# Mamba-2 block with a mixture-of-experts FFN on one core: D times x moved onto the PE, the z gate read straight from PSUM, and a reordered scan loop

## The chip, the core and the metric

The program runs on one core of a Trainium2 chip. A core has four compute engines with instruction streams of their own: PE (the tensor engine, which is the only one that writes PSUM by matmul), DVE (vector), ACT (scalar, with function tables that have to be loaded), POOL (gpsimd), and SP, which here only issues DMAs. Each engine takes its instructions in the order of its program and stops at the first one whose semaphore has not been reached. The metric is the device time of one execution in microseconds (us).

## The reference

The input is `u` of 8 sequences x 1024 tokens x 128 features. Two residual layers follow each other; the change is in the first.

```python
x = x + layernorm(attn(layernorm(x)))      # the first: a Mamba-2 (SSD) block
x = x + layernorm(ffn(layernorm(x)))       # the second: 8 experts, top 2, plus a shared one

# attn, per sequence: INTER = 256 = 4 heads x 64, state size 128
z, xBC, dt = split(u @ in_proj_w)          # 256, 512 and 4 columns
xBC = silu(causal_conv1d(xBC, conv_w, conv_b))          # 4 taps
x, Bm, Cm = split(xBC)                     # 256, 128, 128
dt = softplus(dt + dt_bias)
y = ssd(x, dt, A, Bm, Cm) + D_param * x    # D_param: one number per head
g = y * silu(z)                            # the z gate
g = g * rsqrt(mean(g * g) + EPS) * norm_w
return g @ out_proj_w
```

## The kernel before

**Tiling.** A tile is 128 tokens. A sequence has 8 tiles (`TPS`), a group (`MT`) is 4 of them (512 tokens), so a sequence has two halves. Features lie on partitions: `xbc[:, par, c, :]` holds the four 128-feature parts of xBC for one sequence (c = 0 and 1 are x, 2 is B, 3 is C), `zs` holds silu(z), `gbuf` holds y and then g, 2 x 128 features by 1024 tokens. The scan runs tile by tile, and its chunk is a tile.

**The loop.** `FIRST` prepares sequence 0. Then `emit(n)` runs for n = 0 to 6: it scans sequence n, projects and convolves sequence n + 1, and finishes the output of the sequence before. I call one such round a pass. All five engines walk through the same hand-written list `STEPS` (line 229), and each emits its own part of a step. What stands early in the list is early on every engine that has a part in the step. `LAST` (line 262) is the hand-written list for the scan of sequence 7, with FFN steps between, and `PAIR` runs the FFN. In the first pass (n = 0) the steps that belong to the previous sequence's second half, as `('outproj', 1)`, `('chain', 1)` and `('newton', 1)`, are left out.

**The steps**, with what each engine does in them (k is the tile or the half):

- `job`: PE projects one 128-feature part of the next sequence into the pair of banks `proj` (L1360, four matmul instructions); ACT reads it, either as `a0` with scale and bias into `xbc` (L616) or as silu into `zs` (L620, jobs of z). There is one pair, so a job waits until the previous part has been read: by the three `conv` steps on DVE (L1032) or by the z read.
- `silu`: ACT, in place in `xbc` (L624). Silu and Exp are in different tables; a change costs an `ACT_TABLE_LOAD`.
- `exp`: PE makes the exponents of the decay matrix (L1306, L1307), ACT takes Exp into `LE[:, k, 1, :]` (L605). Steps 4 to 7 are for this sequence, 8 to 11 for the next.
- `chunk`: PE transposes x and B and makes the scores in `sx_bank` (L1314 to L1320); DVE makes `Xdt` (L1013) and multiplies scores into `LE` (L1020, called m below); ACT copies `Btok` (L609); POOL decays the state (`Sd`, L774), multiplies C into `LE` (L804, called ch) and makes `Xw` (L811), in this order.
- `upd`: PE makes the state update in the bank `apart` (L1326), DVE adds it to `Sd` as the new `St` (L999). It waits for POOL's `Sd` of the next chunk. In the scan of sequence 7 the update goes to `ys_bank[:, 256:512]` instead (L1333).
- `state`: PE makes y of the tile in `ys_bank[:, 0:256]`: for each half c of the features and each of its two heads a matmul with `Xdt` and one with `St`, each 64 columns of the array wide (L1342). DVE adds D times x to it and writes `gbuf` (L1046, two instructions). `y_done` counts tiles, and the next `state` on PE waits for it.
- `gate` (0 or 1): DVE multiplies a half of `gbuf` by `zs` (L1054). `g_done` counts halves.
- `square`, `sum`, `ms`, `outproj`, `chain`, `newton`, `apply`, `x1`, `back`, `logits`: the rest of a half. ACT squares (L630), POOL sums (L818), PE takes the mean (L1379) and projects (L1371), DVE gathers the statistics (`chain`, L925 to L937), POOL does 13 small linked instructions of a Newton iteration and then normalises four tiles into `xn_tile` (`newton`, L852 to L830), ACT scales (`apply`, L644), POOL adds (`x1`, L837), PE transposes back (L1390) and makes the router's logits (L1397).

An fp32 matmul of the program is two MATMUL instructions in the trace.

Of the kernel before, what the change touches and what calls it, by code (L numbers as in the profile page):

```python
# [5 lines left out]
def ssd_moe_block(nc, dram, out):  # L6
# [40 lines left out]
    with ExitStack() as ctx:  # L47
        def sb(name, shape, dt=f32):
            return ctx.enter_context(nc.sbuf_tensor(name, shape, dt))
# [167 lines left out]
        def wait(eng, name, value):  # L217
# [13 lines left out]
            ('chunk', 0), ('exp', 4), ('conv', 0),  # L231
            ('chunk', 1), ('conv', 1), ('state', 0), ('conv', 2), ('square', 1), ('sum', 1), ('upd', 0),
            ('outproj', 1), ('exp', 5),
            ('chunk', 2), ('ms', 1), ('exp', 6), ('chain', 1), ('job', 1), ('conv', 3), ('upd', 1), ('state', 1),
            ('conv', 4), ('conv', 5), ('exp', 7), ('exp', 8), ('newton', 1),
# [2 lines left out]
            ('chunk', 5), ('exp', 9), ('upd', 4), ('sum', 0), ('conv', 7), ('state', 4), ('outproj', 0), ('conv', 8),
            ('ms', 0), ('chain', 0), ('job', 3),
            ('chunk', 6), ('exp', 10), ('conv', 9), ('silu', 1), ('conv', 10), ('logits', 0), ('upd', 5), ('exp', 11),  # L240
            ('newton', 0), ('apply', 0), ('state', 5), ('conv', 11),
            ('chunk', 7), ('silu', 3), ('state', 6), ('upd', 6), ('back', 1), ('job', 5), ('silu', 2), ('state', 7),
            ('gate', 1), ('logits', 1), ('x1', 0),
# [1270 lines left out]
```

## Time and profile before

| | |
|---|---|
| median of 3 runs | 612.13 us (611.88 to 613.03) |
| profiled execution, own time | 611.26 us |
| its span | 609.4 us, so 1.86 us lie around it |
| PE, PEld, DVE, ACT, POOL busy | 81, 57, 73, 59, 57% of the span |
| granted clock of the tensor engine, mean | 0.944 of full speed |
| instructions | 10669 |

How to read it: the shares are averages over stages that differ. The prologue ends at about 88 us, the seven passes at about 399 us, the scan of sequence 7 with its FFN steps at about 470 us, and the FFN alone fills the rest. Which engine ends a wait has to be read inside a pass. The time around the span is taken as fixed.

### The profile page before, as it was taken

The page shows a single profiled execution, that of the slowest core. Times are in us where ns is not written, and L with a number is a line of the kernel's source. Part 1 is how long each engine was busy: PE and PEld are TensorE (multiplying, and loading weights), DVE is VectorE, ACT ScalarE, POOL GpSimd, SP SyncE. Part 2 cuts the span into 40 slices and gives each one's busy share as a digit, 9 for nine tenths or more (in the row PEclk, how much of TensorE's full clock was granted, in tenths as well). Part 3 has the DMA queues.
Part 4 walks back from the last instruction along what each step waited for, and adds up shares of the span by engine and source line. Part 5 has one row for each costly group of instructions (what it writes and reads, how often), then busy time and mean ns, then how long its engine had stood idle before and what let it go on. Part 6 is the DMA issues. An engine that isn't in the chain of part 4 may idle for free.

```text
span 609.4 us, 10669 instructions
## 1 busy us (share of the span) xinstructions
PE 496.2 (81%) x3297; PEld 348.2 (57%) x3326; DVE 446.0 (73%) x1311; ACT 362.0 (59%) x612; POOL 349.3 (57%) x797
## 2 busy tenths in 40 slices
PE   0788337978988988888888898878996899999993
PEld 0567114645665665665665665655765577767773
DVE  5782508878978978978978978965873777777655
ACT  0774555495685685685776776763343666556651
POOL 2856004557667667657757757748666355565444
PEclk9997559999999999999999999985996999999997
DMA  9500030120120220121121021020503656755641
GB/s 249 120 2 6 13 135 2 53 89 2 72 88 3 70 89 6 67 89 31 42 88 55 19 89 53 19 87 29 134 18 83 139 136 158 175 149 140 146 119 52
DMA packets 43666, 47.49 MB, mean 78 GB/s; under 512 B 7403, under 2 KB 25884, under 8 KB 43611
## 3 DMA queue, kind: packets, MB, share of 16 engines
q1 hardware_dynamic: 42363, 46.35, 27.6%
q10 hardware_dynamic: 1248, 0.48, 0.3%
q8 instruction: 27, 0.44, 0.3%
q14 instruction: 28, 0.23, 0.1%
HBM read 37.73 MB, written 4.78 MB: 70 GB/s over the span
## 4 chain that ended last, share of the span: by engine, by line
PE 33%; DVE 24%; POOL 15%; issue 12%; ACT 12%; DMA 3%; SPq 1%; DVEq 0%; POOLq 0%; ACTq 0%
PE proj L1360 9%; DVE xbc L1032 7%; PE proj L1414 6%; PE ys_bank L1441 4%; DVE st L925 3%; PE sx_bank L1441 3%; POOL xn_tile L830 3%; DVE LE L1020 3%; PE ys_bank L1342 2%; POOL LE L804 2%; ACT on L644 2%; ACT xbc L616 2%; DVE gbuf L1046 2%; DVE mv L928 1%; DVE Xdt L1013 1%
## 5 line engine op out<-in xcount | busy, mean ns | idle before, releaser
L1032 DVE SCALAR_TENSOR_TENSOR xbc<-proj,cw,xbc 128x1021 f32<-128x1021 f32 (+2 forms) x90 | 114.9, 1277 | 14.4 <-ACT xbc L616 13.2
L1360 PE MATMUL proj<-xT_all,w_in 128*128 128x512 f32 x180 | 91.8, 635 | 10.8 <-DVE xbc L1032 8.0
L811 POOL TENSOR_TENSOR Xw<-Xdt,dec_all 128x256 f32<-128x256 f32 x56 | 34.5, 615 | 108.2 <-DVE Xdt L1013 108.0
L681 ACT ACTIVATE exp_bank<-proj,b 128x512 f32<-128x512 f32 x64 | 42.4, 663 | 50.7 <-PE proj L1414 39.6
L804 POOL TENSOR_TENSOR LE<-LE,xbc 128x512 f32<-128x512 f32 x56 | 71.4, 1274 | 0.0
L1414 PE MATMUL proj<-xT_all,w 128*128 128x512 f32 x128 | 64.7, 605 | 1.8 <-ACT exp_bank L681 1.7
L616 ACT ACTIVATE xbc<-proj,cb,cw 128x1024 f32<-128x1024 f32 x30 | 36.2, 1206 | 49.7 <-PE proj L1360 49.7
L1046 DVE SCALAR_TENSOR_TENSOR gbuf<-xbc,dskip,ys_bank 128x128 f32<-128x128 f32 x128 | 38.3, 340 | 30.4 <-PE ys_bank L1342 30.4
L1342 PE MATMUL ys_bank<-LE,Xdt 128*64 128x128 f32 x512 | 52.8, 290 | 8.3 <-POOL LE L804 4.2
L1360 PEld LDWEIGHTS proj<-xT_all,w_in 128*128 128x128 f32 x180 | 32.2, 199 | 39.3 <-issue 23.5
L605 ACT ACTIVATE LE<-exp_bank 128x512 f32<-128x512 f32 x64 | 38.2, 597 | 23.5 <-PE exp_bank L1307 22.7
L1013 DVE TENSOR_TENSOR Xdt<-sx_bank,dt_all 128x256 f32<-128x256 f32 x64 | 26.7, 417 | 31.1 <-PE sx_bank L1316 30.8
L1342 PEld LDWEIGHTS ys_bank<-LE,Xdt 128*64 128x64 f32 x512 | 29.5, 138 | 32.7 <-issue 24.1
L1342 PE MATMUL ys_bank<-LE,St 128*64 128x128 f32 x448 | 44.9, 278 | 0.0
L1020 DVE TENSOR_TENSOR LE<-LE,sx_bank 128x512 f32<-128x512 f32 x64 | 43.3, 676 | 0.0
L1441 PEld LDWEIGHTS sx_bank<-w,LE 128*128 128x128 f32 x240 | 31.5, 199 | 11.1 <-issue 11.1
L774 POOL TENSOR_TENSOR Sd<-St,tot_all 128x256 f32<-128x256 f32 x48 | 29.6, 617 | 13.6 <-DVE St L996 10.1
L1441 PEld LDWEIGHTS ys_bank<-w,xbc 128*128 128x128 f32 x224 | 28.8, 192 | 10.8 <-issue 7.6
L1441 PE MATMUL sx_bank<-w,LE 128*128 128x128 f32 x240 | 34.4, 288 | 0.1
L624 ACT ACTIVATE xbc<-xbc 128x1024 f32<-128x1024 f32 x32 | 33.7, 1056 | 0.2
L1371 PE MATMUL tail_bank<-w_out,gbuf 128*128 128x128 f32 x256 | 33.0, 283 | 0.2 <-DVE gbuf L1054 0.2
L1371 PEld LDWEIGHTS tail_bank<-w_out,gbuf 128*128 128x128 f32 x256 | 31.4, 197 | 2.3 <-issue 1.7
(212 smaller groups left out, 1235.9 us busy)
## 6 DMA issues: line engine op xcount, KB each, us to landing
LE<-e_rows SPq DMA_DIRECT2D x8, 1024.0 KB, 5.5
zs<-gates SPq DMA_DIRECT2D x16, 512.0 KB, 6.0
LE<-gates SPq DMA_DIRECT2D x16, 512.0 KB, 6.9
LE<-e_rows SPq DMA_DIRECT2D x8, 768.0 KB, 4.2
x_all<-in_u SPq DMA_DIRECT2D x16, 256.0 KB, 5.9
x_all<-on SPq DMA_DIRECT2D x16, 256.0 KB, 4.3
out_dram<-LE SPq DMA_DIRECT2D x15, 256.0 KB, 2.4
csl<-cs_rows SPq DMA_DIRECT2D x48, 4.0 KB
```

The costliest lines, as they stand in the source:

```text
L605: nc.scalar.activation(LE[:, k % TPS, 1, :], exp_bank[:, 0, :], ACT.Exp).then_inc(S["exp_done"], 1)
L616: nc.scalar.activation(xbc[:, 1 - par, c, :], seq_cols[pair_of(s, k)], ACT.Identity, scale=cw[:, c, NTAP:KC], bias=cb[:, c:c + 1]).then_in ...
L681: nc.scalar.activation(hbuf[j % 2], src[:, :], ACT.Gelu, bias=b1[:, j:j + 1]).then_inc(S["gelu_done"], 1)
L804: nc.gpsimd.tensor_tensor(e, e, xbc[:, par, NCONV - 1, tile_of(k)].unsqueeze(1) .to_broadcast([P, H, P]), ALU.mult).then_inc(S["ch_done"], 1)
L1020: nc.vector.tensor_tensor(m, m, sx_bank[:, 0:P].unsqueeze(1).to_broadcast([P, H, P]), ALU.mult).then_inc(S["m_done"], 1)
L1032: nc.vector.scalar_tensor_tensor(y, seq_cols[pair_of(s, JOBS.index(c))][:, 0:SEQ - late], cw[:, c, i:i + 1], y, ALU.mult, ALU.add).then_in ...
L1046: last = nc.vector.scalar_tensor_tensor(gbuf[:, c, tile_of(k)], xbc[:, par, c, tile_of(k)], dskip[:, c:c + 1], ys_bank[:, c * P:(c + 1) * ...
L1342: last = mm(ys_bank[a * HD:(a + 1) * HD, c * P:(c + 1) * P], lhs, LE[:, k, 1 - part, h * P:(h + 1) * P], start=(part == 0), stop=(part == ...
L1360: last = mm(seq_pair[pair_of(s, k)][:, m, :], w_in[:, col:col + P], xT_all[:, at:at + MW], start=True, stop=True)
L1371: last = mm(tail_bank[:, t * D:(t + 1) * D], gbuf[:, c, at:at + P], w_out[:, c, :], start=(c == 0), stop=(c == 1))
L1414: last = mm(bank[:, :], w1[:, j * P:(j + 1) * P], src, start=True, stop=True)
L1441: mm(o, hg[q][j][:, tile_of(t)], w2[:, j, :], start=(j == 0), stop=False)
```

## The change

D times x goes to the PE. A constant `skip` is made on POOL in the prologue: the identity with D on its diagonal, one for each half of the features (two more instructions in `casts`, so the PE waits for 9 instead of 7). In each `state` step the PE starts each half c of `ys_bank` with a matmul of `skip` and x over the full array, and the heads' matmuls add to it. DVE's part of `state` is then one instruction, PSUM times `zs` into `gbuf`. The `gate` step is gone, and `g_done` with it; those who waited for a half by `g_done` now wait for its four tiles by `y_done`. `zs` must be ready before tile 0.

`STEPS` has a new order. `LAST` loses its two gates and keeps its order otherwise. `FIRST` and `PAIR` are as before.

```diff
             ('job', 0),
...
-            ('chunk', 3), ('silu', 0), ('state', 2), ('upd', 2), ('job', 4), ('state', 3), ('apply', 1), ('gate', 0),
-            ('chunk', 4), ('job', 2), ('upd', 3), ('square', 0), ('x1', 1), ('back', 0), ('conv', 6),
...
+            ('chunk', 3), ('upd', 2), ('exp', 8), ('silu', 0), ('apply', 1), ('state', 2), ('job', 4),
+            ('chunk', 4), ('state', 3), ('job', 2), ('back', 0), ('upd', 3), ('square', 0), ('x1', 1), ('exp', 9),
...
+                    nc.gpsimd.tensor_scalar(skip[:, c, :], ident[:, :], dskip[:, c:c + 1], None, ALU.mult
+                                            ).then_inc(S["consts_cast"], 1)
...
-                        for c in range(2):
-                            last = nc.vector.scalar_tensor_tensor(
-                                gbuf[:, c, tile_of(k)], xbc[:, par, c, tile_of(k)], dskip[:, c:c + 1],
-                                ys_bank[:, c * P:(c + 1) * P], ALU.mult, ALU.add)
-                        last.then_inc(S["y_done"], 1)
-                    elif what == "gate":
                         if k == 0:
                             dve.wait_ge(S["z_done"], (s + 1) * (NJOB - NCONV))
-                        dve.wait_ge(S["y_done"], s * TPS + (k + 1) * MT)
-                        nc.vector.tensor_tensor(gbuf[:, :, half_of(k)], gbuf[:, :, half_of(k)],
-                                                zs[:, par, :, half_of(k)], ALU.mult).then_inc(S["g_done"], 1)
+                        nc.vector.tensor_tensor(gbuf[:, :, tile_of(k)], ys_bank[:, 0:INTER].rearrange("p (c l) -> p c l", c=2),
+                                                zs[:, par, :, tile_of(k)], ALU.mult).then_inc(S["y_done"], 1)
...
                         for c in range(2):
+                            mm(ys_bank[:, c * P:(c + 1) * P], skip[:, c, :], xbc[:, par, c, tile_of(k)], start=True, stop=False)
                             for part in range(2 if k else 1):
                                 for a in range(2):
                                     h = 2 * c + a
                                     lhs = (Xdt[:, k % 2, :] if part == 0 else St[:, (k - 1) % 2, :])[:, h * HD:(h + 1) * HD]
                                     last = mm(ys_bank[a * HD:(a + 1) * HD, c * P:(c + 1) * P], lhs,
-                                              LE[:, k, 1 - part, h * P:(h + 1) * P], start=(part == 0),
+                                              LE[:, k, 1 - part, h * P:(h + 1) * P], start=False,
                                               stop=(part == 1 or not k))
```

**First place: PE, the middle of a pass**, from `('state', 3)` on. Before (the four L1342 rows are the state, L1314 to L1320 the chunk, L1360 `('job', 2)`, L1326 `('upd', 3)`, L1390 `('back', 0)`):

```order
L1342 MATMUL ys_bank<-LE,Xdt 64x128 x2
L1342 MATMUL ys_bank<-LE,St 64x128 x2
L1342 MATMUL ys_bank<-LE,Xdt 64x128 x2
L1342 MATMUL ys_bank<-LE,St 64x128 x2
L1314 MATMUL sx_bank<-ident,xbc 128x128
L1315 MATMUL sx_bank<-ident,xbc 128x128
L1316 MATMUL sx_bank<-xbc 128x128
L1320 MATMUL bt_bank<-ident,xbc 128x128
L1360 MATMUL proj<-xT_all,w_in 128x512 x2
L1326 MATMUL exp_bank<-Xw,Btok 128x256
L1390 MATMUL tail_bank<-ident,xn_tile 128x128 x4
```

Of the changed kernel, from the same state on (its lines are 3 or 4 lower; L1334 is the new matmul):

```order
L1334 MATMUL ys_bank<-xbc,skip 128x128
L1339 MATMUL ys_bank<-LE,Xdt 64x128 x2
L1339 MATMUL ys_bank<-LE,St 64x128 x2
L1334 MATMUL ys_bank<-xbc,skip 128x128
L1339 MATMUL ys_bank<-LE,Xdt 64x128 x2
L1339 MATMUL ys_bank<-LE,St 64x128 x2
L1357 MATMUL proj<-xT_all,w_in 128x512 x2
L1387 MATMUL tail_bank<-ident,xn_tile 128x128 x4
L1322 MATMUL exp_bank<-Xw,Btok 128x256
L1302 MATMUL exp_bank<-csr,csl 128x512
```

The state has two full-width matmuls more, one ahead of each pair of heads. Chunk 4 has moved ahead of the state, and the back transposes ahead of the update.

**Second place: DVE, from the third `St` to the second chain of a pass**, `('upd', 3)` to `('chain', 0)`. Before:

```order
L999 TENSOR_TENSOR St<-exp_bank,Sd 128x256
L1032 SCALAR_TENSOR_TENSOR xbc<-proj,cw,xbc 128x1021
L1013 TENSOR_TENSOR Xdt<-sx_bank,dt_all 128x256
L1020 TENSOR_TENSOR LE<-LE,sx_bank 128x512
L999 TENSOR_TENSOR St<-exp_bank,Sd 128x256
L1032 SCALAR_TENSOR_TENSOR xbc<-proj,cw,xbc 128x1022
L1046 SCALAR_TENSOR_TENSOR gbuf<-xbc,dskip,ys_bank 128x128 x2
L1032 SCALAR_TENSOR_TENSOR xbc<-proj,cw,xbc 128x1023
L925 BN_STATS st6<-tail_bank 128x6 x4
```

Of the changed kernel:

```order
L1002 TENSOR_TENSOR St<-exp_bank,Sd 128x256
L1035 SCALAR_TENSOR_TENSOR xbc<-proj,cw,xbc 128x1021
L1016 TENSOR_TENSOR Xdt<-sx_bank,dt_all 128x256
L1023 TENSOR_TENSOR LE<-LE,sx_bank 128x512
L1035 SCALAR_TENSOR_TENSOR xbc<-proj,cw,xbc 128x1022
L1002 TENSOR_TENSOR St<-exp_bank,Sd 128x256
L1035 SCALAR_TENSOR_TENSOR xbc<-proj,cw,xbc 128x1023
L1050 TENSOR_TENSOR gbuf<-ys_bank,zs 128x2x128
L928 BN_STATS st6<-tail_bank 128x6 x4
```

The pair of L1046 has become the single L1050, which now stands behind the third tap; the rest is the same work.

**Third place: ACT, the last third of a pass**, from exp step 10 (before) or 11 (after) on. Before:

```order
L605 ACTIVATE LE<-exp_bank 128x512
L624 ACT_TABLE_LOAD
L624 ACTIVATE xbc<-xbc 128x1024
L655 ACTIVATE logits<-bt_bank 128x32
L605 ACT_TABLE_LOAD
L605 ACTIVATE LE<-exp_bank 128x512
L644 ACTIVATE on<-tail_bank,shift,rst 128x128 x4
L609 ACTIVATE Btok<-bt_bank 128x128
L624 ACT_TABLE_LOAD
L624 ACTIVATE xbc<-xbc 128x1024
```

Of the changed kernel:

```order
L606 ACTIVATE LE<-exp_bank 128x512
L625 ACT_TABLE_LOAD
L625 ACTIVATE xbc<-xbc 128x1024 x2
L656 ACTIVATE logits<-bt_bank 128x32
L645 ACTIVATE on<-tail_bank,shift,rst 128x128 x4
L610 ACTIVATE Btok<-bt_bank 128x128
L625 ACTIVATE xbc<-xbc 128x1024
L621 ACTIVATE zs<-proj 128x1024
```

In this third of a pass the exps stand ahead of the silus, with one table load in place of three; over a whole pass there are four in place of six. The silu of part 2, which stood behind the z read at the end of a pass, now stands ahead of the logits.

## Rows read from the trace of the kernel before

**Rows 1.** Windows: busy us (instructions) of each engine; clock; first pass, fifth pass, last scan

```profile
88.17:131.39 43.22, 34.72 (x237) 21.66 (x238) 33.11 (x66) 25.84 (x38) 21.56 (x35) 0.97 0.10 39
265.42:310.09 44.67, 38.60 (x285) 26.66 (x288) 37.66 (x98) 31.08 (x49) 29.94 (x58) 1.00 0.17 55
399.40:470.00 70.60, 57.67 (x378) 43.45 (x379) 48.12 (x164) 28.15 (x61) 45.52 (x103) 0.81 0.25 68
```

**Rows 2.** Timeline of PE in the fifth pass: start us, us, engine, line

```profile
269.63 0.66 PE L1342 MATMUL ys_bank<-LE,Xdt 128*64 128x128 f32 x8
270.22 0.70 PE L1326 MATMUL exp_bank<-Xw,Btok 128*128 128x256 f32 x2
270.76 1.95 PE L1371 MATMUL tail_bank<-w_out,gbuf 128*128 128x128 f32 x16
272.54 0.38 PE L1306 MATMUL exp_bank<-csr,csl 128*128 128x512 bf16 x1
...
285.80 0.44 PE L1342 MATMUL ys_bank<-LE,Xdt 128*64 128x128 f32 x4 [0.69 <-POOL LE L804]
...
287.43 1.88 PE L1360 MATMUL proj<-xT_all,w_in 128*128 128x512 f32 x4
289.14 0.59 PE L1326 MATMUL exp_bank<-Xw,Btok 128*128 128x256 f32 x2
...
290.01 0.29 PE L1314 MATMUL sx_bank<-ident,xbc 128*128 128x128 f32 x1
...
308.14 0.44 PE L1342 MATMUL ys_bank<-LE,Xdt 128*64 128x128 f32 x4
...
309.17 1.06 PE L1397 MATMUL bt_bank<-w_gate,xT_all 128*128 128x8 f32 x8
```

**Rows 3.** Timeline of DVE in the fifth pass

```profile
275.07 0.88 DVE L925 BATCH_NORM_STATS2 st<-tail_bank 128x6 f32<-128x128 f32 x4
...
290.59 1.28 DVE L1032 SCALAR_TENSOR_TENSOR xbc<-proj,cw,xbc 128x1021 f32<-128x1021 f32 x1 [0.33 <-ACT xbc L616]
...
295.94 0.88 DVE L925 BATCH_NORM_STATS2 st<-tail_bank 128x6 f32<-128x128 f32 x4
...
302.71 0.42 DVE L999 TENSOR_TENSOR St<-exp_bank,Sd 128x256 f32<-128x256 f32 x1
303.04 0.60 DVE L1046 SCALAR_TENSOR_TENSOR gbuf<-xbc,dskip,ys_bank 128x128 f32<-128x128 f32 x2
303.55 1.28 DVE L1032 SCALAR_TENSOR_TENSOR xbc<-proj,cw,xbc 128x1023 f32<-128x1023 f32 x1
```

**Rows 4.** Timeline of POOL in the fifth pass

```profile
284.26 1.27 POOL L804 TENSOR_TENSOR LE<-LE,xbc 128x512 f32<-128x512 f32 x1
...
300.34 0.20 POOL L852 TENSOR_TENSOR pn_a<-nt_y 128x8 f32<-128x8 f32 x1
...
306.17 1.28 POOL L804 TENSOR_TENSOR LE<-LE,xbc 128x512 f32<-128x512 f32 x1
```

**Rows 5.** Groups by line (shape, count, busy us, mean ns)

```profile
L1371 PEld LDWEIGHTS tail_bank<-w_out,gbuf 128*128 128x128 f32 x256 | 31.4, 197 | 2.3 <-issue 1.7
...
L1054 DVE TENSOR_TENSOR gbuf<-gbuf,zs 128x1024 f32<-128x1024 f32 x16 | 20.2, 1265 | 1.4 <-DVE gbuf L1046 0.5
```

**Rows 6.** Timeline of ACT at the end of the first pass

```profile
130.33 1.01 ACT L620 ACTIVATE zs<-proj 128x1024 f32<-128x1024 f32 x1
```

**Rows 7.** Windows of the last scan, all engines

```profile
412.00:425.00 13.00, 10.45 (x53) 7.16 (x54) 7.31 (x37) 4.34 (x10) 10.24 (x25) 0.50 0.02 5
425.00:452.00 27.00, 26.56 (x217) 20.52 (x216) 19.58 (x67) 10.61 (x23) 17.70 (x31) 0.99 0.40 99
```

**Rows 8.** Timelines of PE and of DVE in the last scan

```profile
399.99 0.33 PE L1314 MATMUL sx_bank<-ident,xbc 128*128 128x128 f32 x1 [0.43 <-ACT xbc L624]
...
451.42 2.05 PE L1371 MATMUL tail_bank<-w_out,gbuf 128*128 128x128 f32 x16 [0.19 <-DVE gbuf L1054]
...
454.33 0.88 DVE L925 BATCH_NORM_STATS2 st<-tail_bank 128x6 f32<-128x128 f32 x4
```

More of the change, by code:

```diff
@@ L79, in ssd_moe_block @@
         dskip = sb("dskip", [P, 2])
+        skip = sb("skip", [P, 2, P])
         ident = sb("ident", [P, P])
@@ L201, in ssd_moe_block @@
             xdt_done m_done ch_done xw_done sd_done c_done u_done s_ready y_done
-            g_done sq_done sqs_done ms_done ms_read out_done chained newton on_done x1_done xn3_done
+            sq_done sqs_done ms_done ms_read out_done chained newton on_done x1_done xn3_done
             tr_done xft_done lg_done lg_read route route_exp compared kept weighed gtt_done gt_done gd_out f1_done
@@ L230, in ssd_moe_block @@
             ('job', 0),
[L231 to L235, printed above, removed]
-            ('chunk', 3), ('silu', 0), ('state', 2), ('upd', 2), ('job', 4), ('state', 3), ('apply', 1), ('gate', 0),
-            ('chunk', 4), ('job', 2), ('upd', 3), ('square', 0), ('x1', 1), ('back', 0), ('conv', 6),
[L238 to L243, printed above, removed]
+            ('chunk', 0), ('conv', 0),
+            ('chunk', 1), ('conv', 1), ('conv', 2), ('square', 1), ('state', 0), ('exp', 4), ('sum', 1), ('upd', 0),
+            ('outproj', 1),
+            ('chunk', 2), ('exp', 5), ('ms', 1), ('exp', 6), ('chain', 1), ('job', 1), ('upd', 1), ('exp', 7),
+            ('conv', 3), ('state', 1), ('newton', 1), ('conv', 4), ('conv', 5),
+            ('chunk', 3), ('upd', 2), ('exp', 8), ('silu', 0), ('apply', 1), ('state', 2), ('job', 4),
+            ('chunk', 4), ('state', 3), ('job', 2), ('back', 0), ('upd', 3), ('square', 0), ('x1', 1), ('exp', 9),
+            ('conv', 6),
+            ('chunk', 5), ('conv', 7), ('upd', 4), ('conv', 8), ('sum', 0), ('outproj', 0), ('state', 4), ('ms', 0),
+            ('chain', 0), ('exp', 10), ('job', 3),
+            ('chunk', 6), ('exp', 11), ('conv', 9), ('silu', 1), ('state', 5), ('silu', 2), ('upd', 5), ('conv', 10),
+            ('logits', 0), ('conv', 11), ('state', 6), ('newton', 0), ('upd', 6), ('apply', 0),
+            ('chunk', 7), ('x1', 0), ('silu', 3), ('job', 5), ('back', 1), ('state', 7), ('logits', 1),
         ]
@@ L269, in ssd_moe_block @@
             ('back', 0), ('x1', 1),
-            ('chunk', 4), ('compare', 1, 0, 0), ('gate', 0), ('first', 0, 0, 2), ('square', 0), ('logits', 0),
+            ('chunk', 4), ('compare', 1, 0, 0), ('first', 0, 0, 2), ('square', 0), ('logits', 0),
             ('gated', 0, 0, 0), ('gated', 0, 0, 1), ('first', 0, 0, 3), ('state', 4), ('keep', 1, 0, 0),
@@ L276, in ssd_moe_block @@
             ('chunk', 7), ('second', 0, 0, 2), ('first', 0, 1, 0), ('state', 6), ('second', 0, 0, 3), ('apply', 0),
-            ('stats', 0, 0, 0), ('x1', 0), ('first', 0, 1, 1), ('back', 1), ('state', 7), ('gate', 1),
+            ('stats', 0, 0, 0), ('x1', 0), ('first', 0, 1, 1), ('back', 1), ('state', 7),
             ('first', 0, 1, 2), ('logits', 1), ('tail', 0), ('tail', 1), ('gated', 0, 1, 0), ('reduce', 1, 0, 0),
@@ L308, in ssd_moe_block @@
         WHEN = {
-            "chunk": "s", "state": "s", "upd": "s", "gate": "s", "silu": "p", "conv": "p", "sizes": "p", "job": "p",
+            "chunk": "s", "state": "s", "upd": "s", "silu": "p", "conv": "p", "sizes": "p", "job": "p",
             "stats": "p", "coefs": "p", "norm": "p", "turn": "p", "dt": "p", "casts": "p",
@@ L510, in gates_in @@
                 else:
-                    sp.wait_ge(S["g_done"], 2 * (NSEQ - 1))
+                    sp.wait_ge(S["y_done"], TPS * (NSEQ - 1))
                 of_q = of_pair(i).rearrange("(q j a t) l -> q a j (t l)", q=2, a=2, t=MT)
@@ L618, in emit @@
                         else:
-                            wait(act, "g_done", s * 2)
+                            wait(act, "y_done", s * TPS)
                             nc.scalar.activation(zs[:, 1 - par, c - NCONV, :], seq_cols[pair_of(s, k)], ACT.Silu
@@ L627, in emit @@
                         g = (s - k) * 2 + k
-                        act.wait_ge(S["g_done"], g + 1)
+                        act.wait_ge(S["y_done"], (g + 1) * MT)
                         wait(act, "ms_done", g)
@@ L1263, in sizes @@
                 if k == 4:
-                    pe.wait_ge(S["consts_cast"], 7)
+                    pe.wait_ge(S["consts_cast"], 9)
                     pe.wait_ge(S["fixed_in"], 16 * (TPS + 1))
@@ L1365, in emit @@
                         g = (s - k) * 2 + k
-                        pe.wait_ge(S["g_done"], g + 1)
+                        pe.wait_ge(S["y_done"], (g + 1) * MT)
                         wait(pe, "xft_done", g - 1)
```

## The prediction

> **What bounds the kernel now.** I read the windows first. The seven passes take half of the span, and in the fifth no engine is full: PE works 38.6 of 44.67 us, DVE 37.7, ACT 31.1, POOL 29.9, at full clock [rows 1]. So a wait chain sets the length of a pass. The chain of waits repeats from the second pass to the seventh (44.65 to 44.8 us apart); its pieces are named here with the timelines that show their starts [rows 2 to 4]. It begins with the pass at 265.42 [rows 1] and runs:
>
> - A: job 0 and chunk 0 on PE, then DVE in its own order (m, three taps, chunk 1, state 0, the first `St`, chunk 2) to the start of the first chain at 275.07: 9.65 us.
> - B: chain, then POOL's Newton steps, its normalisation, `Sd` and ch (ended 285.53 [rows 4]), then PE's state 3 at 285.80: 10.73.
> - C: state 3, chunk 4 and job 2 on PE, then ACT's a0, then the tap of DVE at 290.59: 4.79.
> - D: DVE alone up to the second chain at 295.94: 5.35.
> - E: chain, chunk 6 on DVE, `Xw` and the start of Newton on POOL at 300.34: 4.40.
> - F: Newton, normalisation, `Sd` and ch, ended 307.45 [rows 4]; state 7 starts at 308.14: 7.80.
> - G: state 7 and logits on PE to 310.09: 1.95.
>
> Sum 44.67. POOL's Newton chain is on the path twice; DVE's gates are not in A to G, because behind each of them PE or POOL is waited for.
>
> **The cost of a state on PE.** Outproj's sixteen full-width instructions, each with weights of its own, start 272.54 - 270.76 = 1.78 us before the next group [rows 2], 0.111 apart. `skip` is the same shape; two matmuls are four instructions, 0.445. A state of 8 narrow instructions lasts 270.22 - 269.63 = 0.59 and one of 16 lasts 309.17 - 308.14 = 1.03 [rows 2]. Eight cost 0.44, so 0.15 is left over for going from full width to narrow and back. Now each state does this twice. I take **0.60 per state**: 0.445 + 0.15. The bound below is 0.445. For the bound above: the weight load of that shape lasts 0.197 [rows 5]; four of them quite uncovered would add 0.79, so 1.39. Outproj hides all its loads, and the narrow matmuls' loads are hidden too, hence 0.60 and no more.
>
> The Trainium skill (TensorEngine Tiling (Array Packing), Key Properties) says that changing the tiling mode drains the engine. By that rule alone the change is doubtful, since it doubles the changes of mode; counted without it, a pass of eight states would gain 1.2 us of PE time over my sum. The trace agrees that there is a price: 0.15 for in and out.
>
> So PE gets 8 x 0.60 = 4.8 us per pass, 43.4 of 44.67. DVE loses in each state 0.51 - 0.33 = 0.18 (the pair's start to the next tap, and the time that an `St` of the same 128x256 shape from PSUM takes [rows 3]; the new instruction is unseen, bound 0 and 0.25 saved) and two gates of 1.27 [rows 5]: 1.4 + 2.5 = 3.9. ACT loses two table loads. POOL gets two small instructions in the prologue, where it idles.
>
> **The pass anew.** I follow A to G in the new order, by hand.
>
> - A: state 0 is shorter by 0.18. But outproj now precedes chunk 2 on PE and state 0 is longer there, and DVE's chunk 2 then waits about 0.07 for it: 9.54.
> - B: unchanged, 10.73. PE's chunk 4 comes before state 3 now and fits ahead of ch.
> - C: state 3 is 1.63, job 2 1.71, back and update together 0.87 (289.14 to 290.01 [rows 2]), 0.3 until the result is out, and `St` on DVE 0.33: 4.85. Chunk 4 (0.6) has left, which pays for state and back.
> - D: same work, less 0.18: 5.17. State 4 on PE is done 0.6 earlier than DVE asks for it.
> - E: 4.40; chunk 6 on PE is ready 0.7 early.
> - F: before, PE's job 5 kept state 7 until 308.14, 0.42 after ch could have released it with the 0.27 seen at 285.80. In the new order `back` and job 5 are done 0.5 before. So 7.11 + 0.27 = 7.38.
> - G: 1.95 + 0.60 = 2.55.
>
> Sum 44.62, **0.05 less per pass, 0.3 in six.** PE's reserves (0.5 to 0.8 at four places) are what the new order lives on; the DVE time saved becomes waiting.
>
> **The first pass** has no first chain, and its end waited for ACT: the z read at 130.33 stands behind two silus and a table load [rows 6], and the pass takes 43.22 [rows 1]. The new order has that load behind it. On DVE gate 0 and four shorter states bring the taps forward: by the same walk the second chain starts 29.0 us into the pass, job 5 ends at 38.8 and state 7 at 40.4. That is **2.8 less** (at least 1.2, if ACT still ends it; at most 3.5).
>
> **The last scan** begins at 399.99, 0.43 late because of a silu [rows 8]; that silu is now done earlier: **-0.5**. Then PE matters. From 412 to 425 the granted clock is 0.50, that is 1.2 GHz, after PE had stood idle; there the skip matmuls cost double, 1.1 per state, for states 1 and 2. The matmul after state 2 falls behind the rise and gets 0.8 of that back, so PE is 0.9 late at state 3. From 425 to 452 PE is busy 26.56 of 27.00 [rows 7], with no reserve: five states more cost 3.0. So the last outproj moves from 451.42 by 3.8 and its end is about 457.1. The missing gate 1 (1.2) doesn't help it. The last chain waited for DVE's own reductions until 454.33 [rows 8], which hides 1.1: **+2.7** for all that follows (between +0.5 and +4.5). The FFN after it is as before.
>
> Sum: -0.3 - 2.8 - 0.5 + 2.7 = -0.9 on the profiled execution's 611.26, thus 610.4. Its median of runs stands 0.87 higher, 612.13, so the forecast for the median is **611.2**. A measurement of this kernel tells about 0.2% (1.2 us) from no change.
>
> **The rivals.**
>
> *PE becomes the bound (slower).* The price of a state weighs much: each 0.1 costs 0.2 in a pass (state 3 and state 7 lie on the path), 1.2 in six, 0.2 in the first and 0.7 or more in the last scan, so 2.1. From 0.65 on the forecast turns to slower than before; at 0.80 the kernel takes 615.4, and beyond 0.80 PE's reserves of 0.5 are gone and it goes up by 8 x 6 x 0.1 per 0.1: 0.90 gives about 620. For it: a narrow matmul has never stood right behind a full one inside a state, and weight loads of 0.197 have to slip between [rows 5]. Against it: the 0.15 left over [rows 2] already holds one such change in each direction. Chance 0.27.
>
> *The change of width costs nothing in the middle (faster).* Then a state costs 0.445: 0.155 less, 3.2 us by the same factor: 608.0. Against it stand the two blocks of 8 and 16. Chance 0.10.
>
> *The last scan stays at full clock (faster).* The PE idles between state 0 and the mean of half 1, and the clock has fallen by 412 [rows 7]. The skip matmuls of states 7 and 0 fill part of those gaps. Without the fall PE is some 1.7 less late: 609.5. Against it: the gap is POOL's sum, which the change doesn't shorten. Chance 0.15. The Trainium skill (TensorE: Matmul & The Clock Gate, the table of why this matters) says that idle gaps between bursts bring the clock down and steady work keeps it up; by that rule this rival is possible, and the trace agrees in the fall at 412.
>
> The forecast itself, with every term in its bounds, holds 0.48, between 608.7 and 613.5.
>
> **How the numbers follow.** 611.2 is the likeliest case. To the range belong the two faster cases down to 607 and the slower one up to a price of 0.80: **607.0 to 616.0**. Faster by over 0.2%, below 610.9: half of the forecast's case less a little (0.21) and most of the two faster ones (0.21), 0.42. Slower, above 613.35: 0.25 and a little of the forecast's case, 0.29. Within: 0.29.
>
> **What would show it.** In the profile after: (1) a state of 16 + 4 instructions lasts about 1.63 and the four skip instructions are 0.111 apart; (2) DVE's new instruction has about 0.42 mean and DVE's busy time falls by some 31; (3) PE's busy time rises by about 38; (4) passes two to seven are 44.6 apart with ch before state 3 and state 7 still the last to be waited for; (5) the first pass lasts about 40.4; (6) the last scan, from its chunk 0 to the last chain, is 2.7 longer. The prediction is wrong if a pass waits elsewhere than I followed it: most easily at DVE's chunk 2, where my walk leaves 0.07, or at job 5 and back, where it leaves 0.5.

## The result: 1.4% slower

The changed kernel takes 621.1 us (median of 5 runs, 618.22 to 622.76), the kernel before 612.13 (610.36 to 614.75); the ratio is 1.0139, with a 95% interval of 1.0104 to 1.0174. The forecast was 611.2, the range 607.0 to 616.0. The profiled execution takes 619.05 us, its span 617.2 against 609.4. It lies 2.05 under its median, that of the kernel before only 0.87, so the rows below can explain 7.8 of the 9.0 us.

The windows of the changed kernel, for the first pass, one middle pass from state 0 to state 0, and the last scan up to its last chain, in the columns of [rows 1] (us; busy us and instructions of PE, PEld, DVE, ACT, POOL; clock):

```profile
88.38:131.05 42.67, 40.23 (x272) 26.45 (x271) 29.80 (x55) 24.21 (x36) 21.50 (x35) 0.97 0.12 44
272.16:317.79 45.63, 44.31 (x320) 31.35 (x319) 34.16 (x88) 28.57 (x46) 29.84 (x59) 1.00 0.15 54
405.00:462.10 57.10, 50.28 (x365) 38.79 (x364) 34.98 (x109) 21.20 (x44) 33.13 (x61) 0.91 0.26 67
```

A middle pass was 44.67 with PE at 38.6 and DVE at 37.7. It is 45.63 now, with DVE at 34.2 and PE at 44.3: PE fills 97% of it. The view of waits lists two for PE in the fifth pass (engine, line, releaser: us, times, longest):

```profile
PE sx_bank L1310 <- DVE LE L1023: 1.0, 1, 1.0
PE bt_bank L1376 <- ACT Btok L610: 0.2, 1, 0.2
```

There is a third that the view doesn't list: ahead of state 7 the next group starts 0.70 after `back` did, where the other `back` of the pass takes 0.44. So PE isn't quite as full as 97% says.

The page's chain that ended last points the same way. Before, PE held 33% of it and DVE 24%. After:

```profile
PE 54%; POOL 20%; issue 10%; DVE 9%; ACT 4%; DMA 2%; SPq 0%; POOLq 0%; DVEq 0%; ACTq 0%
```

Why PE is full shows in its timeline around state 3 of the fifth pass, which answers to state 3 at 285.80 in [rows 2]:

```profile
288.49 0.27 PE L1316 MATMUL bt_bank<-ident,xbc 128*128 128x128 f32 x1
288.60 0.39 PE L1334 MATMUL ys_bank<-xbc,skip 128*128 128x128 f32 x2
288.92 0.44 PE L1339 MATMUL ys_bank<-LE,Xdt 128*64 128x128 f32 x4
289.19 0.39 PE L1339 MATMUL ys_bank<-LE,St 128*64 128x128 f32 x4
289.51 0.49 PE L1334 MATMUL ys_bank<-xbc,skip 128*128 128x128 f32 x2
289.92 0.44 PE L1339 MATMUL ys_bank<-LE,Xdt 128*64 128x128 f32 x4
290.19 0.39 PE L1339 MATMUL ys_bank<-LE,St 128*64 128x128 f32 x4
290.51 1.98 PE L1357 MATMUL proj<-xT_all,w_in 128*128 128x512 f32 x4
```

Read the starts, not the durations: a row's duration runs on past the next start. The state lasts 290.51 - 288.60 = **1.91**, where it lasted 1.03 and I forecast 1.63. A group of four narrow instructions costs 0.22 where narrow stands on both sides of it (as in e1 below). Here, of the two narrow blocks' 0.59 each (0.27 + 0.32), 0.15 is not work, and the two skip pairs take 0.32 and 0.41 where their work is 0.22. By position: leaving full width costs 0.10 on the full group and 0.05 on the narrow one; going back costs 0.10 on the narrow group and some 0.10 on a short full group behind it.

States that begin behind a wait, behind the short bf16 mask matmul or behind the logits last 1.98 to 1.99. Of the eight in a pass five do, so that a state lasts on average 5/8 x 0.96 + 3/8 x 0.88 = **0.93 longer**, where 0.60 was forecast.

Not all of it is new time on PE. In the kernel before, the group ahead of a state paid the 0.10 for leaving full width; now the skip pair inside the state pays it. Before, the transpose ahead of state 0 started 269.63 - 269.43 = 0.20 before it, now 0.11:

```profile
269.43 0.27 PE L1320 MATMUL bt_bank<-ident,xbc 128*128 128x128 f32 x1
269.63 0.66 PE L1342 MATMUL ys_bank<-LE,Xdt 128*64 128x128 f32 x8
```

```profile
272.05 0.27 PE L1316 MATMUL bt_bank<-ident,xbc 128*128 128x128 f32 x1
272.16 0.39 PE L1334 MATMUL ys_bank<-xbc,skip 128*128 128x128 f32 x2
```

So where a state stands right behind other work, PE gets 0.88 - 0.10 = 0.78 more (0.87 behind the mask matmul). Where PE waits ahead of the state, the full 0.96 counts.

### The profile page after: what moved, and what is told of

The parts are those of the page before. It is cut to its first block, busy times and chain, and to the rows that moved or that the text cites. A ratio compares the mean times of both kernels' runs of the same rounds, so it can differ in the third digit from the quotient of the medians.

```text
span 617.2 us, 11117 instructions
## 1 busy us (share of the span) xinstructions
PE 539.4 (87%) x3582; PEld 385.0 (62%) x3582; DVE 418.8 (68%) x1231; ACT 344.2 (56%) x598; POOL 347.6 (56%) x799
## 4 chain that ended last, share of the span: by engine, by line
PE 54%; POOL 20%; issue 10%; DVE 9%; ACT 4%; DMA 2%; SPq 0%; POOLq 0%; DVEq 0%; ACTq 0%
PE proj L1411 9%; PE proj L1357 6%; PE ys_bank L1339 6%; PE sx_bank L1438 5%; PE ys_bank L1438 4%; PE ys_bank L1334 4%; POOL xn_tile L833 3%; POOL LE L807 3%; PE tail_bank L1368 3%; POOL Sd L777 2%; POOL Xw L814 2%; DVE st L928 2%; PE bt_bank L1394 2%; DVE LE L1023 2%; PE exp_bank L1322 2%
## 5 line engine op out<-in xcount | busy, mean ns | idle before, releaser
L682 ACT ACTIVATE exp_bank<-proj,b 128x512 f32<-128x512 f32 x64 | 42.4, 663 | 51.6 <-PE proj L1411 40.4
L1334 PE MATMUL ys_bank<-xbc,skip 128*128 128x128 f32 x256 | 59.1, 313 | 1.3 <-DVE St L1002 0.6
L1339 PE MATMUL ys_bank<-LE,Xdt 128*64 128x128 f32 x512 | 56.7, 300 | 0.0
L1334 PEld LDWEIGHTS ys_bank<-xbc,skip 128*128 128x128 f32 x256 | 39.5, 191 | 17.6 <-issue 13.6
L1050 DVE TENSOR_TENSOR gbuf<-ys_bank,zs 128x256 f32<-128x256 f32 x64 | 26.8, 418 | 23.8 <-PE ys_bank L1339 23.4
L610 ACT ACTIVATE Btok<-bt_bank 128x128 f32<-128x128 f32 x64 | 17.6, 276 | 39.1 <-PE bt_bank L1316 38.3
L1302 PE MATMUL exp_bank<-csr,csl 128*128 128x512 bf16 x64 | 25.2, 394 | 12.9 <-DMA csl<-cs_rows 9.5
L1002 DVE TENSOR_TENSOR St<-exp_bank,Sd 128x256 f32<-128x256 f32 x42 | 17.7, 422 | 26.6 <-PE exp_bank L1322 17.2
L1339 PEld LDWEIGHTS ys_bank<-LE,Xdt 128*64 128x64 f32 x512 | 25.5, 136 | 15.7 <-issue 0.4
```

Of the source, the lines that this page charges most:

```text
L682: nc.scalar.activation(hbuf[j % 2], src[:, :], ACT.Gelu, bias=b1[:, j:j + 1]).then_inc(S["gelu_done"], 1)
L1334: mm(ys_bank[:, c * P:(c + 1) * P], skip[:, c, :], xbc[:, par, c, tile_of(k)], start=True, stop=False)
L1339: last = mm(ys_bank[a * HD:(a + 1) * HD, c * P:(c + 1) * P], lhs, LE[:, k, 1 - part, h * P:(h + 1) * P], start=False, stop=(part == 1 or n ...
```

## Experiments

Each experiment was timed beside the kernel before on the same chip, which took 612.1 to 612.6 us there; ratios are to those runs. "Pass" is state 0 to state 0 in the middle of the profiled run. The clock of the passes is full unless said.

**e1, skip in 64 columns.** The same products, without a change of width inside a state.

```diff
-  mm(ys_bank[:, c * P:(c + 1) * P], skip[:, c, :], xbc[...], start=True, stop=False)
+  for a in range(2):
+      mm(ys_bank[a * HD:(a + 1) * HD, c * P:(c + 1) * P], skip[:, c, a * HD:(a + 1) * HD],
+         xbc[...], start=True, stop=False)
```

> The changed kernel, with D times x added by four matmuls of 64 weight columns per state (eight instructions) in place of two of 128 columns (four instructions). Same products, same order of the loop. Theory W (the dear part of a state is that full-width and 64-column matmuls follow each other four times in it): no change of width is left inside a state, so a state of 16 + 8 instructions lasts 1.03 + 8 x 0.055 = 1.47 instead of 1.91, a pass falls from 45.65 to about 44.6 (PE's part at states 3 and 7 and in front of them) and the whole to about 612. Rival O (the new order of the loop is what is slower): the passes stay near 45.6 and the whole near 620. Rival L (any extra weight load between these short matmuls lies open, whatever its width): eight loads more instead of four, state 2.1 or longer, whole above 621.

Measured: 608.49 us, ratio 0.9937 (0.9914 to 0.9959), so faster than the kernel before and 3.5 below what was expected. Its timeline of PE, state 4 of the fifth pass:

```profile
289.77 0.44 PE L1335 MATMUL ys_bank<-xbc,skip 128*64 128x128 f32 x4
290.04 0.39 PE L1341 MATMUL ys_bank<-LE,Xdt 128*64 128x128 f32 x4
290.26 0.39 PE L1341 MATMUL ys_bank<-LE,St 128*64 128x128 f32 x4
290.48 0.39 PE L1335 MATMUL ys_bank<-xbc,skip 128*64 128x128 f32 x4
290.69 0.39 PE L1341 MATMUL ys_bank<-LE,Xdt 128*64 128x128 f32 x4
290.91 0.39 PE L1341 MATMUL ys_bank<-LE,St 128*64 128x128 f32 x4
291.23 1.05 PE L1378 MATMUL bt_bank<-ones,sq 128*128 128x1 f32 x8
```

291.23 - 289.77 = 1.46: 24 instructions, 0.055 each, and the 0.15 once. Eight loads more are all hidden. Rival O (the order) falls, and so does rival L for loads of 64 columns; for those of 128, e6 answers. A pass is 44.39, where 44.6 was expected.

**e2, the second skip at the end of the state.** The same instructions, two changes of width fewer.

```diff
   for c in range(2):
-      mm(ys_bank[c], skip[:, c, :], ..., start=True, stop=False)
+      if c == 0:
+          mm(ys_bank[c], skip[:, c, :], ..., start=True, stop=False)
       ...the four or eight narrow matmuls of c...
+  last = mm(ys_bank[:, P:2 * P], skip[:, 1, :], ..., start=False, stop=True)
```

> The changed kernel, with the second skip matmul of each state (c = 1) moved from the middle of the state to its end, where it closes the sum. Same instructions, two changes of width inside the state's neighbourhood instead of four. Theory W: a state lasts 1.63 to 1.7 (the price I had predicted), a pass 44.8 to 45.0, the whole 614 to 616. Rival O: passes 45.4 or more, whole 619 to 621. Rival L (full-width load of 0.197 open behind narrow matmuls, the change of width itself free): the second skip still stands behind narrow matmuls, so the state stays at 1.85 to 1.91 and the whole near 620.

Measured: 611.57 us, ratio 0.9992 (0.9974 to 1.0009); a pass 44.75; states of 1.66 to 1.75. Moving one matmul gives 9.5 us. The whole is 2.4 below the expected 614 to 616. The last pair costs 0.32 where the same pair in the middle costs 0.41:

```profile
291.55 0.39 PE L1335 MATMUL ys_bank<-xbc,skip 128*128 128x128 f32 x2
291.87 0.44 PE L1340 MATMUL ys_bank<-LE,Xdt 128*64 128x128 f32 x4
...
292.57 0.39 PE L1340 MATMUL ys_bank<-LE,St 128*64 128x128 f32 x4
292.89 0.49 PE L1343 MATMUL ys_bank<-xbc,skip 128*128 128x128 f32 x2
293.21 0.95 PE L1378 MATMUL bt_bank<-ones,sq 128*128 128x1 f32 x8
294.03 0.38 PE L1302 MATMUL exp_bank<-csr,csl 128*128 128x512 bf16 x1
```

The group behind gains as well: the mean of squares takes 294.03 - 293.21 = 0.82 behind the full-width pair, and 0.91 behind narrow matmuls (e1: 291.23 to 292.14). State 4 lasts 1.66 - 1.03 = 0.63 longer than before; less 0.10 ahead and 0.09 behind, PE gets 0.44 more, which is the bare work of four instructions. The count of changes is that of the kernel before.

**e3, no skip matmuls.** The line of `skip` is taken out (`start=(part == 0)` on the others).

> The changed kernel without the skip matmuls: it leaves out D times x altogether, everything else (order of the loop, z gate straight from PSUM) is kept. Theory W: a state is 1.03 again, and with the shorter DVE part a pass is 44.0 to 44.4; whole 605 to 609, so that the skip matmuls cost 12 to 16 us of the 621. Rival O (the order is slower by itself): passes near 45 and the whole 614 or more though PE and DVE both have less to do than before.

Measured: 603.19 us, ratio 0.986 (0.9831 to 0.9889); states 1.03. So skip costs 17.9 us as written, 8.4 in the places of e2, 5.3 in 64 columns.

These differences hold something else. From the fourth pass on, the granted clock falls within the pass. Three windows: the third pass at full clock, the fifth with the fall, and the place of the fall:

```profile
177.44:220.97 43.53, 38.07 (x288) 27.05 (x287) 33.88 (x88) 28.58 (x46) 29.87 (x59) 1.00 0.17 56
265.18:309.40 44.22, 39.42 (x288) 28.27 (x287) 33.89 (x88) 28.69 (x46) 29.85 (x59) 0.96 0.16 56
298.00:301.00 3.00, 3.00 (x17) 2.36 (x15) 1.71 (x3) 1.52 (x5) 2.84 (x9) 0.56 0.00 0
```

It stands behind a wait of 1.31 ahead of state 6, for DVE's `St` (0.67 in e1):

```profile
297.05 0.57 PE L1338 MATMUL ys_bank<-LE,Xdt 128*64 128x128 f32 x4 [1.31 <-DVE St L1002]
297.34 0.70 PE L1338 MATMUL ys_bank<-LE,St 128*64 128x128 f32 x4
```

From there the groups of the state start 0.43 apart instead of 0.22. The first passes have the same wait and keep the clock, so what decides isn't shown. Four passes lose 0.7 each, some 2.8 us by my estimate. With the clock full, each of the three costs would be that much larger, 20.7 for skip as written.

**e4, the old order.** The changed kernel with the table of steps of the kernel before, less its gates.

> The changed kernel with the order of the loop of the kernel before (its table of steps without the two gates): skip matmuls and the one instruction of DVE per state are kept. Theory W: the states last 1.91 as in the changed kernel, and the old order has less reserve for them (chunk 4 and job 2 behind state 3, job 5 right ahead of state 7), so 620 to 626. Rival O (the new order of the loop costs the 9 us): 610 to 614.

Measured: 631.3 us, ratio 1.0308 (1.0285 to 1.0331), beyond both expectations; a pass 47.12. PE is busy for as long as in the new order (44.35) and stands idle for 2.8 of the pass, against 1.3 in the new one. The new order doesn't cost the 9 us, it saves 10.

**e5, the order alone.** The kernel before in the new order, gate 0 behind state 3, gate 1 behind state 7.

> The kernel before with nothing but the new order of the loop: D times x and the two gates stay on DVE, gate 0 stands behind state 3 and gate 1 behind state 7. Skip and order met differently in the runs so far: with the dear skip matmuls the old order takes 631.3 and the new one 621.1. Theory R (the new order only gives PE's dear states room ahead of ch, and has nothing to give where a state lasts 1.03): 610 to 614, passes 44.4 to 44.9. Rival G (the order is a gain of its own, as large as the 10 us between those two): 602 to 606, passes near 43.5.

Measured: 613.06 us, ratio 1.0006 (0.9991 to 1.0021). By itself the order gives nothing, as theory R had it, but passes last 44.9 to 45.8, longer than I expected: the five from state 0 at 134.08 to 360.99 take 3.6 more than before, and the first pass (38.8 against 41.8, state 0 to state 0) gives 3.0 back. Here too the clock falls, in the three longer of the five passes, behind a wait of 1.65 ahead of state 6 that the kernel before doesn't have:

```profile
270.38:316.09 45.71, 39.59 (x287) 28.29 (x286) 39.59 (x98) 28.82 (x46) 29.90 (x59) 0.96 0.14 54
316.09:360.99 44.90, 38.29 (x288) 27.11 (x287) 39.57 (x98) 28.75 (x46) 29.90 (x59) 1.00 0.16 55
```

The two shorter passes have the same wait. Of the 3.6 some 2.4 (three times 0.8) are the clock's and 1.2 the order's.

**e6, skip twice.** Each skip matmul is issued twice in a row (adds D times x twice): four full-width instructions more, no change of width more.

> The changed kernel with each skip matmul issued twice in a row (it adds D times x twice, so its sum differs): four full-width instructions more in a state, no change of width more. Theory W (work 0.111 per instruction, changes of width cost the rest): a state lasts 1.91 + 0.44 = 2.35; if the 0.09 that the short full-width pair loses between narrow groups is gone with four in a row, 2.26. Rival L (each full-width weight load is open by some 0.2 beside narrow matmuls): 1.91 + 4 x 0.2 = 2.7. PE is then the bound: a pass 45.6 + 8 x 0.35 to 8 x 0.44 = 48.4 to 49.1, whole 640 to 646.

Measured: 648.95 us (two runs), ratio 1.0588 (1.0552 to 1.0623); states of 2.35 and 2.44 (1.91 and 1.99 before), so 0.44 more, exactly four times 0.111. The second group, behind a narrow one, takes 0.64 for four:

```profile
304.71 0.49 PE L1334 MATMUL ys_bank<-xbc,skip 128*128 128x128 f32 x2
305.04 0.39 PE L1335 MATMUL ys_bank<-xbc,skip 128*128 128x128 f32 x2
305.35 0.44 PE L1340 MATMUL ys_bank<-LE,Xdt 128*64 128x128 f32 x4
```

0.44 + 0.20: the surcharge of 0.2 for the two changes stays the same, whatever stands between them, and no load of 128 columns lies open, so rival L falls. Where PE is the bound, 8 x 0.44 = 3.5 makes the pass 3.2 longer (48.86), as expected; the whole is 3 above the range that I gave, since the first pass and the last scan are longer by more.

**e7, old order, skip in 64 columns** (e1's edit and e4's).

> Narrow skip matmuls (state 1.46) in the order of the loop of the kernel before. Skip in 64 columns takes the width changes away, so what is left is the work of 0.43 per state and the order. By the slope seen in that order (states 1.03 to 1.91: 44.67 to 47.12 per pass, with DVE 3.9 shorter): passes 45.4 to 46.0, whole 616 to 621, that is 8 to 12 above the same matmuls in the new order (608.5). If the order mattered only for the dear states: 609 to 612.

Measured: 615.74 us, ratio 1.0056 (1.0038 to 1.0075). A pass is 45.15, somewhat shorter than expected, and the whole 7.3 above the same matmuls in the new order.

**e8, the wait for `ch` and `St` later inside the state,** behind skip and Xdt of c = 0, with e1's edit.

> Narrow skip matmuls in the new order, and the wait for ch and St moved inside the state, behind the skip and Xdt matmuls of c = 0, which need neither. Where PE stands idle ahead of a state (0.25 at state 3, 0.67 at state 6, some 0.5 at state 7) eight instructions of 0.055 now run in that time. Theory W's path (ch, state 3, job 2 and ch, state 7, logits lie on the chain): 0.25 + 0.4 less per pass, 44.38 to 43.7, whole 604 to 606. Rival: PE's idle time ahead of state 3 and 7 is gone into other waits, 607 to 609.

Measured: 608.07 us, ratio 0.9921 (0.99 to 0.9943): not to be told from e1. A pass is 44.13 instead of 44.39, where I expected 43.7: state 7 waits 0.71 for DVE's `m` (0.62 in e1), and state 3 stands right behind PE's own chunk 4. The rival holds.

**e9, old order, no skip** (e3's edit and e4's; leaves out D times x).

> The order of the loop of the kernel before, one DVE instruction per state and no skip matmuls (it leaves out D times x). Fourth corner of the table: order-only took 613.1, new order without skip 603.2 (DVE 3.9 per pass shorter gave 9.9), old order with narrow skip 615.7, with full-width skip 631.3. If DVE's 3.9 per pass is worth the same in the old order, 602 to 604, and the skip then costs 12 narrow and 28 full there against 5.3 and 17.9 in the new order. If DVE's saved time turns into waiting in the old order, as my prediction had it for A to G, 609 to 612, and the skip costs 5 narrow and 20 full.

Measured: 609.8 us, ratio 0.9953 (0.9936 to 0.9969), a pass 44.26. That completes the table (us):

| | D times x and gates on DVE | no skip | skip narrow | skip as written |
|---|---|---|---|---|
| old order | 612.1 | 609.8 | 615.7 | 631.3 |
| new order | 613.1 (e5) | 603.2 | 608.5 | 621.1 |

Taking the adds and gates from DVE (3.9 us per pass by the forecast; its busy time falls by 3.8 in e9) gives 2.3 us in the old order and 9.9 in the new one. The two cells 613.1 and 603.2 hold falls of the clock that the others, by their passes, don't; with them taken out by the estimates above they would be near 610.7 and 600.4. The skip matmuls then cost 21.5 or 17.9 as written, 5.9 or 5.3 in 64 columns.

**e10, outproj 1 behind chunk 2** in the changed kernel, the place that my walk had called weak.

> The changed kernel with outproj 1 behind chunk 2 on PE, where the order before had chunk 2 waited for at stage A (DVE's chunk 2 waited 0.13 behind state 0 and outproj in the changed kernel). If this wait set the length of A, a pass loses 0.1 and the whole 0.6 to 1: 620 to 620.5. Theory P (PE is the bound of a pass: 8 states of 1.91 to 1.99, 1.7 idle): no change that can be told, 620.5 to 621.5, or a little slower since the chain needs outproj's end: 621 to 623.

Measured: 620.09 us, ratio 1.0125 (1.0098 to 1.0152); a pass 45.42 instead of 45.63. The pass of the profile is 0.2 shorter (the wait seen at DVE was 0.13); the runs alone don't tell it from nothing.

**e11, the normalisation of half 0 on POOL behind chunk 3's Sd, ch and Xw,** with e1's edit.

> Narrow skip matmuls in the new order, and on POOL the normalisation of half 0 (four instructions, 1.73) put behind Sd, ch and Xw of chunk 3 instead of ahead of them. ch of chunk 3 ends 1.7 earlier. If POOL alone held state 3, a pass would lose up to 1.7: 598 to 600. But job 4 and chunk 4 end at 282.15 on PE and state 3 starts at 282.46, so only 0.3 is free there before PE itself holds it: 0.3 x 6 = 1.8, whole 606.5 to 608; and back 0 then waits for the later normalisation only if state 3 and job 2 end before it.

Measured: 607.64 us, ratio 0.9929 (0.9908 to 0.995); a pass 44.07 instead of 44.39, as expected, and too little for the runs to tell.

**e12, the same move on POOL in the kernel before.**

> The kernel before with the same move on POOL (normalisation of half 0 behind Sd, ch and Xw of chunk 3). My prediction says that in the kernel before ch of chunk 3 is what state 3 waits for, with PE, DVE and ACT idle: then the pass loses 0.5 to 1.7 and the whole 3 to 10 (602 to 609). If the pass is held elsewhere as well (job 4 and DVE's taps in front of it, back 0 behind it), 611 to 613.

Measured: 610.33 us, ratio 0.9975 (0.9959 to 0.999); a pass 44.38, 0.29 shorter, so both lie between the two expectations. Counted from state 0, ch of chunk 3 now ends 1.7 earlier, but state 3 starts only 0.78 earlier, at 284.95: job 4 is next in line, and it waits for DVE:

```profile
283.04 1.98 PE L1369 MATMUL proj<-xT_all,w_in 128*128 128x512 f32 x4 [0.79 <-DVE xbc L1041]
```

So POOL was on the path of B in the kernel before, with DVE and PE 0.8 behind it. Of that 0.78 the pass keeps 0.29; where the rest goes wasn't traced.

## Why the prediction was wrong

**The step that failed is the price of a state on PE.** "Eight cost 0.44, so 0.15 is left over for going from full width to narrow and back" took the duration of a block for all that the change of width costs. The 0.15 is only the part inside a block of narrow matmuls. Another 0.10 stands in the group ahead of it and up to 0.10 in the one behind, where I didn't look: in e1, outproj's sixteen instructions take 289.77 - 287.89 = 1.88 when a narrow state follows, in e2 291.55 - 289.76 = 1.79 when full-width skip follows.

```profile
287.89 1.95 PE L1370 MATMUL tail_bank<-w_out,gbuf 128*128 128x128 f32 x16
```

In the middle of a state both parts have to be paid: 0.22 of work, 0.10 and 0.10 on the pair, 0.15 on the second narrow block. With 0.32 for the first pair the sum is 0.89, and 0.88 is measured. The same price was missing from piece C: job 2 was taken at 1.71, its length behind a transpose [rows 2], and takes 1.82 behind the narrow matmuls of state 3.

**With the right price the prediction's curve comes to the right whole, but not by its parts.** Mean lengthening of a state, the curve of the prediction (2.1 us per 0.1, and 4.8 per 0.1 beyond 0.80), and the runs, all in the new order:

| | longer by | curve | measured |
|---|---|---|---|
| e1 | 0.44 | 607.8 | 608.5 |
| e2 | 0.69 | 613.1 | 611.6 |
| as written | 0.93 | 621.6 | 621.1 |

The rival "PE becomes the bound" (chance 0.27, about 620 at a price of 0.90) came out near the time. Its parts did not. At 0.93 the curve adds 0.40 + 1.04 = 1.44 to a pass, and 1.02 was measured, 2.5 us less over six. To the first pass it adds 0.4 where 2.3 was measured, to the last scan 1.4 where next to nothing was (point 6). These misses partly cancel, so the fit is partly luck. And PE is the bound of a pass only in part: 0.67 of the 1.02 is C and G, the two states that lie on the path anyway, and 0.30 is A and B, where PE's reserve is used up.

Point by point:

1. A state of 16 + 4 instructions: 1.91 to 1.99, not 1.63; skip instructions 0.111 apart inside a pair, and 0.10 lost on each side that meets narrow ones.
2. DVE's instruction has 0.418 mean (forecast 0.42). DVE's busy time fell by 27.2, not 31.

```profile
L1050 DVE TENSOR_TENSOR gbuf<-ys_bank,zs 128x256 f32<-128x256 f32 x64 | 26.8, 418 | 23.8 <-PE ys_bank L1339 23.4
```

3. PE's busy time rose by 43.2 (forecast 38), though the states alone are 64 x 0.93 = 59.5 longer. Up to some 6 of that were paid ahead of the states before. For the rest, a group's row reaches some 0.17 past the time at which the next can start (outproj: 1.95 against 1.78), and this tail counts as busy wherever the engine then waits. So "38.6 of 44.67" overstated how full PE was before.
4. Passes are 45.65 apart, not 44.6. The pieces A to G, read at the same starts as before, are 9.74, 10.83, 5.17, 5.17, 4.40, 7.43 and 2.90. D and E came as forecast, F 0.05 over. A is 0.20 over, with the 0.07 used up at chunk 2, as feared. B is 0.10 over, since PE reaches state 3 later than ch. C is 0.32 over, for state 3 (0.28) and job 2 behind it (0.11), with a little less elsewhere; G is 0.35 over, for state 7.

```profile
277.77 0.89 DVE L928 BATCH_NORM_STATS2 st<-tail_bank 128x6 f32<-128x128 f32 x4
...
293.77 1.28 DVE L1035 SCALAR_TENSOR_TENSOR xbc<-proj,cw,xbc 128x1021 f32<-128x1021 f32 x1
...
298.94 0.88 DVE L928 BATCH_NORM_STATS2 st<-tail_bank 128x6 f32<-128x128 f32 x4
```

```profile
286.94 1.28 POOL L807 TENSOR_TENSOR LE<-LE,xbc 128x512 f32<-128x512 f32 x1
...
303.34 0.20 POOL L855 TENSOR_TENSOR pn_a<-nt_y 128x8 f32<-128x8 f32 x1
...
309.14 1.28 POOL L807 TENSOR_TENSOR LE<-LE,xbc 128x512 f32<-128x512 f32 x1
```

F has the right length for a wrong reason. The walk let state 7 wait for POOL's ch. That ends at 309.14 + 1.28 = 310.42, but DVE's m of chunk 7, which in the new order stands behind the `St` of update 6, ends at 310.67, and state 7 starts at 310.77:

```profile
309.32 0.42 DVE L1002 TENSOR_TENSOR St<-exp_bank,Sd 128x256 f32<-128x256 f32 x1 [1.34 <-POOL Sd L777]
309.66 0.41 DVE L1016 TENSOR_TENSOR Xdt<-sx_bank,dt_all 128x256 f32<-128x256 f32 x1
309.99 0.68 DVE L1023 TENSOR_TENSOR LE<-LE,sx_bank 128x512 f32<-128x512 f32 x1
```

```profile
310.07 0.60 PE L1387 MATMUL tail_bank<-ident,xn_tile 128*128 128x128 f32 x4
310.77 0.46 PE L1334 MATMUL ys_bank<-xbc,skip 128*128 128x128 f32 x2
...
312.75 1.06 PE L1394 MATMUL bt_bank<-w_gate,xT_all 128*128 128x8 f32 x8
313.67 1.96 PE L1357 MATMUL proj<-xT_all,w_in 128*128 128x512 f32 x4
```

5. The first pass lasts 42.67 (forecast 40.4): PE is busy for 40.2 of it. Gone is the wait for z [rows 6], and with cheap states the gain is there: from its state 0 to the next pass's it is 41.76 before, 41.28 after, 39.35 in e2 and 39.13 in e1. The lengthenings of 0.44 and 0.69 give -2.6 and -2.4, so the -2.8 was a little too much even for 0.60.
6. The last scan, from chunk 0 to the last chain, is 57.10 against 54.34, +2.8 where +2.7 was forecast; right by luck: e2, at 0.69, has only +1.8 and e1, at 0.44, -0.6. What hid the higher price, at least in part, is the clock. Before, it was 0.50 from 412 to 425 [rows 7]; in the profiled run of the changed kernel it fell for part of that time only:

```profile
412.00:418.00 6.00, 3.07 (x20) 2.41 (x19) 5.48 (x15) 0.84 (x2) 5.85 (x6) 0.77 0.01 3
418.00:425.00 7.00, 5.07 (x28) 3.20 (x28) 3.70 (x24) 2.39 (x4) 4.61 (x18) 0.71 0.00 0
```

The rise is not at the same place in every run. e10 has the same last scan step for step, and in its profiled run the second half of state 1 is still at half speed. There the last scan takes 58.86, or +4.5, part of it behind a longer wait for DVE (3.85 against 2.41) whose cause wasn't traced. The third rival, full clock all through, came about in part. The prediction's own terms for this scan don't add up either: states 1 and 2 at 1.1 each less 0.8 make 1.4, and it goes on with 0.9. The silu's 0.43 is gone, as said.

The sum by the rows of the profiled execution: start +0.2, first pass -0.55, six passes and the silu +5.35, last scan +2.8, together +7.8, the difference of the spans.

That DVE's saved time "becomes waiting" was right for the old order (2.3 us of a possible 23, by the forecast's 3.9 in each of six passes) and half wrong for the new one (9.9 us).

## What to carry to other kernels

Count the changes between full-width and 64-column matmuls on TensorE, not only the instructions, and put the foreign one at the edge of its block or cut it to the block's width: the same product cost 17.9, 8.4 or 5.3 us here. Read such a price from the starts of three groups, ahead of, in and behind the block, never from the duration of one. And when two edits come together, measure the four corners: the order gave nothing, the relief of DVE 2.3, both together 8.9. Look at the granted clock of each corner too: with less work on TensorE it fell in two of them.

## What the runs showed of the hardware

- Changing between 128x128 and 128x64 weights costs 0.15 us going narrow and up to 0.20 going back (fp32, 128 columns, full clock), whatever the number of matmuls between (e6).
- Inside a block, 64-column weight loads are hidden down to 0.055 us per instruction and 128-column ones to 0.111, extra loads included (e1, e6).
- A full-width fp32 pair right behind a bf16 matmul of 56 columns starts its follower 0.08 later than behind an fp32 transpose (states of 1.99 against 1.91). Behind the logits (8 columns) and behind a wait it is the same. Whether its weight load causes this was not tried alone.
- The granted clock fell to its lower level (1.2 of 2.4 GHz) behind a wait of 1.31 us in a pass with PE otherwise at work (e3, passes of 44.22 against 43.53), and not behind the same wait in two passes of the same run.
